# A new merged order of the engines' steps in the second and third parts of a hybrid block

**Profile.** The page is one execution under the profiler, slowest core; times in us unless marked ns, Lnnn a source line. Parts: engine busy times, 40 slices in busy tenths (PEclk is TensorE's granted clock), DMA queues, the critical chain, the costliest instruction groups (busy, mean ns, idle before and its releaser), DMA issues.

```text
span 1028.1 us, 6967 instructions; the slowest of 8 cores (1014.8 to 1028.1 us)
## 1 busy us (share of the span) xinstructions
PE 746.8 (73%) x2396; PEld 427.6 (42%) x2396; DVE 739.4 (72%) x937; ACT 561.3 (55%) x468; POOL 284.7 (28%) x114
## 2 busy tenths in 40 slices
PE   4778987799999897415899999986234447431777
PEld 2356664345666645203456566443100122110545
DVE  4469996758889687796456576599988878875732
ACT  2667660466354341101056885934989779999301
POOL 0237773022334230420221210222315314150000
PEclk9669999878888978856688888899565659875989
DMA  8000000202221000055012217000170070000000
GB/s 263 9 1 1 0 1 0 83 0 62 66 76 43 1 0 0 1 107 118 2 60 64 63 54 87 1 0 1 67 76 1 1 82 0 1 0 0 21 1 20
DMA packets 18291, 36.82 MB, mean 36 GB/s; under 512 B 2104, under 2 KB 12864, under 8 KB 17872
## 3 DMA queue, kind: packets, MB, share of 16 engines
q1 hardware_dynamic: 18256, 36.38, 15.7%
HBM read 32.17 MB, written 4.19 MB: 35 GB/s over the span
## 4 chain that ended last, share of the span: by engine, by line
PE 25%; DVE 15%; ACT 11%; issue 2%; POOL 0%; DVEq 0%
PE pb L1389 6%; PE pb L1377 6%; DVE score L885 3%; DVE n_c L892 3%; PE pb L1405 2%; DVE score L879 2%; ACT score L1144 2%; ACT aux L1128 2%; PE pb L1474 2%; PE pb L1415 2%; ACT aux L1134 2%; ACT score L1149 2%; PE pa L1463 2%; ACT score L1139 1%; PE pb L1493 1%
## 5 line engine op out<-in xcount | busy, mean ns | idle before, releaser
L1207 POOL TENSOR_TENSOR aux<-score 128x2048 f32<-128x2048 f32 x32 | 116.0, 3630 | 306.3 <-DVE score L879 306.3
L1377 PE MATMUL pb<-mt,w 128*128 128x512 f32 x256 | 134.7, 678 | 0.1
L1389 PE MATMUL pb<-w,h 128*128 128x256 f32 x512 | 130.1, 415 | 0.0
L98 ACT ACT_TABLE_LOAD x61 | 78.3, 1283 | 76.3 <-PEq L429 74.5
L1389 PEld LDWEIGHTS pb<-w,h 128*128 128x128 f32 x512 | 107.8, 211 | 25.3 <-issue 8.1
L879 DVE TENSOR_SCALAR score<-pa 128x512 f32<-128x512 f32 x128 | 84.2, 684 | 41.1 <-PE pa L1463 32.1
L1474 PE MATMUL pb<-score,v_n 128*32 128x512 f32 x256 | 40.7, 794 | 77.3 <-DVE v_n L905 77.3
L1463 PE MATMUL pa<-q_stack,k_stack 128*128 128x512 bf16 x128 | 55.7, 462 | 53.6 <-DVE score L879 51.3
L885 DVE TENSOR_TENSOR score<-score,aux 128x2048 f32<-128x2048 f32 x32 | 74.5, 2365 | 13.8 <-ACT aux L1134 13.8
L1377 PEld LDWEIGHTS pb<-mt,w 128*128 128x128 f32 x256 | 55.2, 217 | 67.3 <-issue 64.0
L1274 PE MATMUL pb<-h 128*128 128x256 f32 x256 | 66.4, 411 | 13.7 <-DVE state L644 10.1
(11 more groups left out here) (191 smaller groups left out, 1303.0 us busy)
## 6 DMA issues: line engine op xcount, KB each, us to landing
w<-in_w SPq DMA_DIRECT2D x32, 512.0 KB, 3.6
q_stack<-qk_parts SPq DMA_DIRECT2D x32, 128.0 KB, 8.4
k_stack<-qk_parts SPq DMA_DIRECT2D x32, 128.0 KB, 9.1
qk_parts<-w_in_xa SPq DMA_DIRECT2D x1, 1536.0 KB, 5.1
qk_parts<-w SPq DMA_DIRECT2D x1, 1536.0 KB, 5.1
w_in_xa<-in_x SPq DMA_DIRECT2D x2, 512.0 KB, 4.3
w_in_xa<-in_w_in SPq DMA_DIRECT2D x1, 1024.0 KB, 7.7
out<-x_res SPq DMA_DIRECT2D x2, 512.0 KB, 3.0
```

Source lines behind the costliest of these rows:

```text
L98: self.act.preload_act_table_set(name)
L1207: pool.tensor_tensor(att["aux"][:, h % HG], s, s, ALU.mult).then_inc(cos_squared, 1)
L1377: last = pe.matmul(bank, w_1[:, e % 2, k, f * P:(f + 1) * P], mt[:, k], start=k == 0, stop=k == KD - 1)
L1389: last = pe.matmul(pd[:, j // 2, (j % 2) * D:(j % 2 + 1) * D], h1[:, e % 2, f, j * P:(j + 1) * P], w_2[:, e % 2, f, :], start=f == 0, stop ...
```

**Timings so far.**

| | before |
|---|---|
| median of 3 runs | 1034.75 us (1034.32 to 1036.32) |
| the profiled execution | 1029.91 us, span 1028.1 us |
| TensorE matmul (PE) busy | 746.8 us, 73% |
| VectorE (DVE) busy | 739.4 us, 72% |
| ScalarE (ACT) busy | 561.3 us, 55% |
| GpSimd (POOL) busy | 284.7 us, 28% |
| HBM traffic | 35 GB/s over the span |

**Task.**

```python
x = x + hybrid(_layernorm(x))      # Mamba, then a mixture of experts, each with its own LayerNorm
x = x + ffn(_layernorm(x))         # silu(x wg^T) * (x wu^T), then wd; hidden 768, int32 weights / 127
x = x + attention(_layernorm(x))
x = x + ffn(_layernorm(x))

# Mamba: DI = 512 channels, NS = 16 states, a scan over 512 tokens
h = exp(dt * A) * h + (dt * xt) * Bt ;  y = einsum('bdn,bn->bd', h, Ct)
# experts: 8, all of them computed, weighted by the two best of a softmax
out = out + w[..., e:e+1] * (silu(x @ w1[e].T + b1[e]) @ w2[e].T + b2[e])
# attention: 16 heads of 16 columns, q and k of unit length
cos = einsum('bhsd,bhtd->bhst', q, k)
s = (1.0 + arccos(clip(cos, -1.0 + EPS, 1.0 - EPS))) ** (-3.2)
k_tilde = s / sum(s, -1) / sum(s, -2)          # each with its own axis kept
out = einsum('bhst,bhtd->bhsd', k_tilde / max(sum(k_tilde, -1), 1e-12), v)
```

**Change tried.** Only the strings of `WEAVE` change. A letter is a stream, the number after it how many of its steps follow each other; in "x4 o2 x19" four steps of `x` come, then two of `o`, then nineteen of `x`. No step is added, removed or altered, and no step changes its place within its own stream. Cut to what differs for the third part's TensorE and ScalarE and to pieces of VectorE:

```diff
     "second": {
         "dve": ("l4 x1 l2 x1 l2 x4 ...
-               "l1 x1 l1 x2 l1 x9 l9 "),
+               "l1 x1 l1 x2 l2 x4 l1 x12 l7 "),
     "third": {
-        "pe": ("m2 x1 m3 x1 m2 x1 m1 x3 m1 x2 m2 x2 m2 x3 m2 x1 m2 x2 m1 x4 m1 x2 m1 x4 m1 x3 m2 x3 m1 x5 m1 x3 m1 "
-               "x2 m1 x1 m1 x1 m2 x2 m1 x2 m1 x20 o1 m1 x1 m1 x1 m1 x1 m2 x1 m1 x1 m1 o1 m1 x1 m2 x1 m1 x3 m1 x1 m1 "
-               "x1 m1 x1 m2 x4 o1 m3 x1 m1 x1 m1 x1 m1 x1 m2 x1 m2 o1 m2 x2 m4 o1 m4 o1 m14 o1 m8 o1 m3 x1 m1 x1 m2 "
-               "x1 o1 m1 x2 m5 o1 m3 x1 m3 x2 m2 x1 m4 x1 o1 m3 x1 m1 x1 m3 x1 m1 x1 m5 o1 m1 o2 x5 o2 x19 "),
+        "pe": ("m2 x1 m1 x2 m2 x1 m1 x1 m1 x1 m1 x1 m2 x1 m2 x1 m2 x1 m2 x4 m1 x2 m1 x2 m1 x5 m1 x4 m1 x1 m1 x1 m1 "
+               "x2 m1 x5 m2 x3 m2 x4 m1 x4 m2 x2 m1 x19 o1 x1 m3 x2 m2 x1 o1 m2 x3 m2 x3 m1 x1 m1 x1 m1 x2 m2 x1 m1 "
+               "x1 m1 x1 o1 m5 x1 m2 x1 m1 o1 x1 m2 x2 m2 x1 m2 x1 m2 o1 m8 o1 m10 o2 m1 x1 m13 x1 o1 m1 x1 m6 x1 "
+               "m2 x1 m2 x1 m1 x1 m3 o1 x1 m1 x3 m1 x1 m1 o1 m13 x1 m1 o1 x1 o1 x1 o1 x4 o2 x19 "),
         "dve": (
-               "x1 m1 x1 m3 x1 m1 x1 m1 x3 m1 x1 m4 ...
-               "m9 o1 m2 x1 m3 x1 o2 x1 o1 x1 o2 x1 o1 a4 m1 o1 m3 x1 m5 x1 m1 x1 m1 x1 m3 o1 m2 o6 x2 a1 m3 a3 o1 "
-               "m2 x1 m2 x1 m5 x1 m2 o1 m2 o2 x2 a4 o6 x1 o4 x2 o1 x1 o1 x2 o2 x21 "),
+               "x1 m1 x2 m1 x1 m1 x1 m3 x2 m1 x1 m2 ...
+               "m2 x1 a1 x2 m2 x2 m1 x3 a1 x1 a1 m1 x2 m4 o6 a2 o1 a2 m2 o1 m5 o1 m8 o1 m1 o4 a1 o1 a3 m1 o2 m3 x1 "
+               "m7 x1 m5 o1 x2 o4 x1 o1 a4 m6 x1 m4 x1 m1 o1 x1 m1 x1 m3 x1 m1 o4 x2 o3 a4 m6 x1 m2 x2 m8 o3 a2 o1 "
+               "a2 x1 o2 x1 o2 x1 o1 x1 o7 x4 o2 x21 "),
-        "act": ( ... "w5 a1 w1 x1 a2 x1 a1 w1 x2 w4 x2 a1 x1 w1 a3 x1 w5 a1 w1 a3 w6 x8 "),
+        "act": ( ... "a1 x2 a1 x1 a1 x1 a1 w3 x1 w1 x1 w2 x1 a4 x1 w4 a1 w1 a3 w7 x8 "),
```

**Forecast.** No engine was taken as full over the whole third part, so only bubbles count: minus 1.4, minus 6.7, plus 5.3, plus 1.1 sum to minus 1.7 us, the second part nothing; forecast 1033 us, range 1021 to 1044.

**After the run.** New time over old: 0.9701, so faster.

| | before | after |
|---|---|---|
| median | 1035.36 us (1034.32 to 1036.32) | 1004.08 us (1001.60 to 1006.86) |
| ratio, 95% interval | | 0.9701 (0.9676 to 0.9726) |
| profiled execution | 1029.91 us, span 1028.1 us | 1001.60 us, span 999.8 us |
| spans of the eight cores | 1014.8 to 1028.1 us | 996.1 to 999.8 us |

The new order is 3.0% faster, 31 us; the forecast was 1033 us, within 1021 to 1044.

What follows compares the result with a forecast made beforehand.

Steps and rivals of the forecast that it cites:

- The second part was counted as nothing: Second part: Mamba steps after the attention inputs fall from nine to seven, three projections lack fillers; counted nothing, 4 us either way.
- A score stuck behind the output projection: Third part, group 5: all sixteen scores go ahead of sequence 0's 6.72 us projection on TensorE; about minus 6.7 us.
- Group 0's values: Third part: values of group 0 stand ahead of the last expert's last product on a full TensorE; plus 5.3 us.
- The 1.4 us hoped for at the third part's start: Before the router's logits VectorE takes two score tiles fewer, 0.70 us each; minus 1.4 us.
- The end, plus 1.1 us: Near the end: two more 1.28 us table loads, less 0.87 us hidden in a wait and a 0.59 us residual add.
- The way to slower: Values delay sequence 1's attention, projection's 6.7 us not won, two unfilled 2.35 us waits added: about 1043 us; slower 0.40.

**Why the prediction was wrong.**

The forecast was 1033 us with 0.46 for faster; 1004.08 us were measured, a ratio of 0.970. No single cause makes the 31 us: the second part became 13.6 us shorter and the third 9.0 (medians of the cores), and the slowest core, which sets the time, lies 1.8 us behind the median core instead of 7.6. Main cause: VectorE takes a whole Mamba scan step (products, scan and weighing, 9.0 us) more while TensorE is full with the second part's experts, and leaves one weighing and one scan step, instead of two scan steps, behind the serial chain of FFN and attention inputs that ends the part. From the last mix (the last expert's output added) to the third part a core needed 114 us instead of 126.

- **The second part was counted as nothing.** This is the step that failed most. I saw that nine Mamba steps behind the attention inputs became seven, and set against it only that projections now follow each other without a filler. But what stands behind that chain is paid nearly in full: putting two VectorE steps of 2.29 and 4.42 us back there, in the new order, raised the stretch from 112.0 to 119.7 us at equal TensorE time (1.4 us of it because one instruction ran beside GpSimd again), and taking one scan step out of the tail of the old order, with every later step moved up, cut it from 122.9 to 116.0 us, 5.2 us of the part. What stands inside the chain hides in its waits: with a scan step moved ahead of the last mix alone VectorE waited 8.98 us in the FFN, and the total was 1038.6 against 1040.0 us. The longest wait of the part was not the cause either: with the first B and C rows moved ahead of the expert products the first scan step began 7.6 us earlier and the part took 278.8 us as before, since the next B row was late instead. The row to read in the trace before was VectorE's busy time by stretch: 102.91 of 132 us in the experts.
- **The rest of the second part.** With it alone in the new order it took 9.6 us less at the higher clock (granted 0.84 or more over the run), on cores that had not lost time ahead of the experts; one scan step out of the tail explains 5.2 us. Of the other 4.4 us, 2.7 are, by their lengths, two VectorE instructions in that chain that no longer run against GpSimd (below); the rest wasn't isolated. At the lower clock of the first measurement the median gain was 13.6 us: four of eight cores had needed 41 to 44 us for the front, the stretch up to the first expert product, and all eight need 37.5 to 37.6 us in the new order. On core 0 the granted clock was 0.71 in that stretch before and 0.85 after, between the levels of 1.2 and 2.4 GHz. At the higher clock the old front took 41.1 us on 10 of the 22 cores of the runs that kept it (0.78 on one of them, against 0.85 on a core with 37.7 us), and there the second part's gain is 13.4 us. Why the old front lost clock there wasn't tried.
- **A score stuck behind the output projection was to give 6.7 us.** With the last scores of that group made ahead of the projection, its ratios came 47.0 us after those of the group before, instead of 44.6 us in the old order; VectorE's wait of 6.43 us became one of 5.05 us at the residual add. The term was wrong: I priced a wait without asking what stood next in that engine's order.
- **What the later third part did give.** From sequence 1's attention inputs on, the new order alone took 6.6 us off the part. 3.0 us came off in the run with two moves: the useless one above, and one that I hadn't priced, the ratios of group 4 ahead of a score tile and a copy where VectorE waited 6.25 us for TensorE. They came 4.9 us earlier at once; what that move gives alone was not run. ScalarE was busy 54.65 us of 60 there after, against 46.02 before.
- **Group 0's values were to delay the last expert by 5.3 us.** That was miscounted from the strings: in both traces the values follow the last expert product, at 637.49 us before (core 3) and 618.37 us after (core 0). The 1.4 us hoped for at the third part's start, from two score tiles fewer ahead of the router, did not show either: on core 0 its first expert product came 21.7 us after its start before and after.
- **The end, plus 1.1 us:** the two more table loads around an Exp that moved there came as priced, 1.28 us each. From the sigmoid's end to the second arctangent's, 13.4 us passed instead of 9.1, of which 3.6 us are the Exp itself: 0.7 us net, as the loads filled two waits, of 1.05 and 0.79 us, where one of 0.87 us was counted.
- **Between, in the third part,** up to the attention inputs of sequence 1, 5 us were won that no term had. The two VectorE instructions named above account for 4.1 us of it by their lengths; no run isolated it. With the whole third part new, the run with the two steps put back shows the same on two cores: 90.4 and 92.1 us from the last mix to the end of the attention inputs, against 97.4 in the old order at the higher clock.
- **The range** rested on terms that I had found in the third part, and the second part, where VectorE had 29 us of slack beside a full TensorE, was given 4 us either way. The way to slower adds up, by its own terms (1033, 6.7 and twice 2.35 us), to 1044 us and not 1043.

The Trainium skill, "Perfetto Trace Analysis", section "Optimization Strategy", says that where the most-contended engine changes over time, interleaving the regimes can help. The trace agrees: VectorE's 9.7 us more beside a TensorE busy 131.6 and 131.8 us made the experts 0.4 us longer on core 0, and 1.4 us at the higher clock.

What stays open: the clock's share. At the higher clock the second part's new order is worth 9.6 us, or 13.4 us where the old front was long. The whole third part's is worth 10.8 and 11.9 us on two cores of the run with the two steps put back, whose clock was slightly lower (0.88 and 0.89 in the experts against 0.90 to 0.92). Added up, an estimate from parts of different runs, that makes 20 to 25 us of 984 to 987, or 2.1 to 2.6%, where the first measurement gave 3.0%. The whole of the new order was not run at that clock, so how much of the difference the clock makes is not shown.

**What to carry to other kernels.**

With static orders, look first for a serial chain that ends a barrier-bounded part, and at what each engine still has to do behind it: in this kernel those steps were paid nearly in full, those in front of or inside the chain's waits were not. To move work there, every later step of the stream has to move up with it; here one step moved alone, or one long wait removed, only made the next wait longer. And read the busy time of the engine that is not the bottleneck, stretch by stretch, before pricing single waits.

**What the runs showed of the hardware.**

Two VectorE instructions of the attention inputs took up to nine times (L850) and up to twice (L856) as long when GpSimd was at work. The timelines of VectorE and of GpSimd before, core 3:

```profile
430.01 1.62 DVE L850 TENSOR_SCALAR ss<-ss 128x128 f32<-128x128 f32 x1
432.44 3.56 DVE L856 TENSOR_TENSOR h<-h,ss 128x2048 f32<-128x2048 f32 x1 [0.81 <-ACT ss L1118]
```

```profile
429.21 2.34 POOL L1174 TENSOR_TENSOR y<-y,state 128x1024 f32<-128x1024 f32 x1
431.51 2.35 POOL L1177 TENSOR_TENSOR y<-y,state 128x1024 f32<-128x1024 f32 x1
433.93 4.28 POOL L1174 TENSOR_TENSOR y<-y,state 128x1024 f32<-128x1024 f32 x1
```

and VectorE after, core 0, where GpSimd had finished its add before:

```profile
421.89 0.23 DVE L850 TENSOR_SCALAR ss<-ss 128x128 f32<-128x128 f32 x1
422.92 2.29 DVE L856 TENSOR_TENSOR h<-h,ss 128x2048 f32<-128x2048 f32 x1 [0.81 <-ACT ss L1118]
```

The first ended when GpSimd's first add did (431.6 us), the second 2.1 us after the end of the other add (433.9 us), close to its own length of 2.29 us: it waited, it was not slowed. It went the other way too: GpSimd's next add, of 2.34 us by itself, ended 2.2 us after VectorE's second instruction (436.0 us). In the third part the same two took 2.13 and 4.50 us before and 0.23 and 2.28 after, on all eight cores. The Trainium skill, "SBUF — State Buffer", section "Who interferes with whom", says that a `tensor_scalar` in a 2-port mode, or a `tensor_tensor` with both inputs in SBUF beside a GpSimd instruction that reads SBUF, waits for the whole of the instruction that came first. The trace agrees in the waits of both instructions, 1.4 us in the `tensor_scalar` (1.62 against 0.23) and 1.3 us in the `tensor_tensor` (3.56 against 2.29); that the first ran in a 2-port mode no row here shows.
